# 64 experts with resident down-weights, addressed by a TensorE register; eight linear experts split over two engines; three steps of the last stage on GpSimd

### What does this kernel compute?

```python
def _L1_ffn_ref(x, expert_sel, keys, values):          # 64 experts, 4 kept
    xf = x.reshape(-1, d)
    sel = jax.nn.sigmoid(xf @ expert_sel.T)
    sel_val, sel_idx = jax.lax.top_k(sel, 4)
    gates = jnp.zeros((N, 64)).at[jnp.arange(N)[:, None], sel_idx].set(sel_val)
    h = jnp.einsum('nd,kde->nke', xf, keys)
    return jnp.einsum('nke,kev->nv', jax.nn.relu(h) * gates[:, :, None], values)

def _L2_ffn_ref(x, Wr, Wi, Wo):                        # 8 linear experts, 2 kept
    topk_p, topk_i = jax.lax.top_k(jax.nn.softmax(xf @ Wr, axis=-1), 2)
    ...                                                # hmix: x @ Wi[e] of the kept e
    ...                                                # o: hmix @ Wo[e] of the kept e
    return jnp.sum(o * topk_p[:, :, None], axis=1)

def _L3_ffn_ref(x, w1, b1, w2, b2):                    # the last stage
    # bitlinear: rmsnorm, round rows of x to 8 bits, weights to -1, 0, 1, product, scale back, bias
    h = jax.nn.gelu(bitlinear(x, w1, b1), approximate=False)
    return bitlinear(h, w2, b2)

x = x + _L1_ffn_ref(_layernorm(x), ...)
x = x + _L2_ffn_ref(_layernorm(x), ...)
x = x + _L3_ffn_ref(_layernorm(x), ...)
```

### What does the change do?

64 experts: all down-weights are loaded into SBUF (4 MB, eight DMAs) at the stage's start; only up-weights are loaded for each block; TensorE loads four registers a chunk from the table and addresses the down-weights by them; the load ring is released after the up-product instead of the down-product. Linear experts: experts 0 to 3 are added by VectorE as before, experts 4 to 7 are scaled by ScalarE, summed by GpSimd and added to x once a group; six instead of four result banks. Last stage: normalising, the rounding of x and the residual add go to GpSimd. For room in SBUF, two weights of an earlier stage are released after it, and the one-hot ring is halved.

```diff
 def ffn_linear_experts(p, name):
+                    def scale_experts(g, a, b, first):
+                        if b == 0:
+                            act.wait_ge(*gates_ready.at(g, 1))
+                        act.wait_ge(*y_psum.at(g, ORDER.index((b, 1)) + 1))
+                        if not (first and b < 2):
+                            act.wait_ge(*sum_steps.at(g, b - 1))
+                        for e in range(4):
+                            last = nc.scalar.activation(scaled[:, b % 2, e, :], bank_of(g, b, 1)[:, batch(e)], ACT.Copy,
+                                                        scale=gates[:, a, b, 4 + e:5 + e])
+                        last.then_inc(scaled_ready.sem, 1)
...
+                        pool.wait_ge(*scaled_ready.at(g, b + 1))
+                        nc.gpsimd.tensor_tensor(halves[:, b % 2], scaled[:, b % 2, 0:2, :], scaled[:, b % 2, 2:4, :], ALU.add)\
+                            .then_inc(sum_steps.sem, 1)
+                        pool.wait_ge(*sum_steps.at(g, b + 1))
+                        nc.gpsimd.tensor_tensor(sums[:, b, :], halves[:, b % 2, 0, :], halves[:, b % 2, 1, :], ALU.add)\
+                            .then_inc(sums_ready.sem, 1)
...
-                        add_experts(g, 0)
-                        add_experts(g, 4)
+                        add_experts(g, a, 0)
                         if not last:
                             chain = router.begin(dve, g + 1, L_BANK)
-                        row_statistics(p, dve, g, added, 8 * G)
+                        add_experts(g, a, 2)
                         if not last:
-                            router.finish(dve, g + 1, chain, gates[:], gates_ready)
+                            router.finish(dve, g + 1, chain, gates[:, 1 - a], gates_ready)
+                        add_sums(g)
+                        row_statistics(p, dve, g, sums_added)
 def ffn_sigmoid_experts(p, name):
+    LOADS = 8
-        x_in, w_in = t("x_in", [128, X_RING, GT]), t("w_in", [128, X_RING, PER_CHUNK, 256])
+        x_in, w_in = t("x_in", [128, X_RING, GT]), t("w_in", [128, X_RING, PER_CHUNK, 128])
+        values_w = t("values_w", [128, E * 128])
...
+                for i in range(LOADS):
+                    part = slice(i * E * 128 // LOADS, (i + 1) * E * 128 // LOADS)
+                    sp.dma_start(values_w[:, part], ins["L1_ffn_values"][:, part]).then_inc(weights_in.sem, 16)
...
-                            sp.wait_ge(*once(down_psum, n - X_RING + 1))
+                            sp.wait_ge(*once(up_psum, n - X_RING + 1))
...
+                column = [[pe.alloc_register(f"{name}_column_{i}_{k}") for k in range(PER_CHUNK)] for i in range(3)]
+                def expert(n, k):
+                    return ds(pe.snap(column[n % 3][k], min_val=0, max_val=(E - 1) * 128), 128)
                 def turn(n):
+                    pe.load(column[n % 3], table[0:1, n // CHUNKS, PER_CHUNK * (n % CHUNKS):PER_CHUNK * (n % CHUNKS + 1)])
...
-                        last = mm(Y_BANK[n % 2][:, batch(k)], lhsT=relu[:, n % T_RING, batch(k)], rhs=w_in[:, n % X_RING, k, 128:256], start=True, stop=True)
+                        last = mm(Y_BANK[n % 2][:, batch(k)], lhsT=relu[:, n % T_RING, batch(k)], rhs=values_w[:, expert(n, k)], start=True, stop=True)
 def quantised_ffn(p, name, out):
+            @block.gpsimd
+            def _(pool):
+                def normalised(g, first=False):
+                    if not first:
+                        pool.wait_ge(*h_psum.at(g - 1, 1))
+                    nc.gpsimd.memset(carry[:], 0.0)
+                    for b in range(G):
+                        one = ds(g * G + b, 1)
+                        nc.gpsimd.tensor_scalar(xn[:, batch(b)], rows_of_x(p, g, b), p.rstd[:, one], p.shift[:, one],
+                                                ALU.mult, ALU.add).then_inc(xn_ready.sem, 1)
+                def scaled(g):
+                    pool.wait_ge(*q_steps.at(g, 5))
+                    nc.gpsimd.memset(carry[:], 0.0)
+                    for b in range(G):
+                        nc.gpsimd.tensor_scalar(xn[:, batch(b)], xn[:, batch(b)], scale[:, b:b + 1], ROUND, ALU.mult, ALU.add)\
+                            .then_inc(xn_scaled.sem, 1)
+                def add_rows(g):
+                    pool.wait_ge(*added_steps.at(g, G))
+                    nc.gpsimd.tensor_tensor(rows_of_x(p, g, 0, G), rows_of_x(p, g, 0, G), y[:], ALU.add).then_inc(x_done.sem, 1)
+                def body(g, a, left):
+                    if left >= 2:
+                        normalised(g + 2)
+                        scaled(g + 2)
+                    add_rows(g)
...
                 def quantise_x(g):
-                    normalise(p, dve, g, xn, xn_ready)
...
-                    for b in range(G):
-                        v.tensor_scalar(xn[:, batch(b)], xn[:, batch(b)], scale[:, b:b + 1], ROUND, ALU.mult, ALU.add).then_inc(q_steps.sem, 1)
...
-                    v.tensor_tensor(rows_of_x(p, g, 0, G), rows_of_x(p, g, 0, G), y[:], ALU.add).then_inc(x_done.sem, 1)
```

More of the change, by code:

```diff
@@ L161, in weight @@
         return p.w[name], ins[src or name]
+    p.weight = weight
     square = ["L0_attn_WQ", "L0_attn_WK", "L0_attn_WV", "L0_attn_WO", "L0_xattn_w_q", "L0_xattn_w_k",
@@ L200, in load_all @@
     p.w["L3_V"] = sb(p, ctx, "w_L3_V", [128, 128])
-    for n, shape in (("L0_ffn_W1", [128, 8, 256]), ("L0_ffn_W2", [128, 8, 2, D]), ("L2_ffn_WiT", [128, 8, 128]),
+    for n, shape in (("L2_ffn_WiT", [128, 8, 128]),
                      ("L2_ffn_Wo", [128, 8, D]), ("L3_ffn_w1T", [128, 512]), ("L3_ffn_w2T", [128, 512])):
@@ L249, in _, with place_weights @@
                 tables.vector(dve)
+FIRST_ONLY = (("L0_ffn_W1", [128, 8, 256]), ("L0_ffn_W2", [128, 8, 2, D]))
+def place_weights(p, ctx, named):
+    for n, shape in named:
+        p.w[n] = sb(p, ctx, "w_" + n, shape)
+        p.later.append((p.w[n], p.inputs[n]))
 def load_later(p, sp):
@@ L257, in load_later @@
     sp.wait_ge(w_in.sem, 16 * len(p.later))
+    p.later = []
 def clear_slots(p, sp):
@@ L1128, in ffn_linear_experts, with bank_of, every_group @@
     E = 8
-    xn_ready, xnT_psum, xnT_ready, y_psum, added, gates_ready = p.plan(
-        xn_ready=G, xnT_psum=1, xnT_ready=1, y_psum=2 * G, expert_added=2 * G * 4, gates_ready=1)
+    xn_ready, xnT_psum, xnT_ready, y_psum, added, scaled_ready, sum_steps, sums_ready, sums_added, gates_ready = p.plan(
+        xn_ready=G, xnT_psum=1, xnT_ready=1, y_psum=2 * G, expert_added=G * 4, experts_scaled=G, expert_sum_steps=G,
+        expert_sums_ready=G, expert_sums_added=1, gates_ready=1)
     prep, product = p.plan(stage_prepared=0, product_psum=0)
-    Y_BANK, L_BANK, M_BANK = p.bank[0:4], p.bank[7], p.bank[6]
+    Y_BANK, L_BANK, M_BANK = p.bank[0:6], p.bank[7], p.bank[6]
     ORDER = [(0, 0), (1, 0), (0, 1), (1, 1), (2, 0), (3, 0), (2, 1), (3, 1)]
+    def bank_of(g, b, i):
+        return Y_BANK[(2 * G * g + ORDER.index((b, i))) % 6]
+    def every_group(units):
+        for g in range(NG):
+            units(g, g % 2, 1, g == 0, g == NG - 1)
     with ExitStack() as ctx:
@@ L1137, in ffn_linear_experts @@
         wi, wo, wio = w["L2_ffn_WiT"], w["L2_ffn_Wo"], t("wio", [128, E, D])
-        gates = t("gates", [128, G, E])
+        gates = t("gates", [128, 2, G, E])
+        scaled, halves, sums = t("scaled", [128, 2, 4, D]), t("halves", [128, 2, 2, D]), t("sums", [128, G, D])
         router = Router(p, ctx, name, E, 2)
@@ L1165, in units @@
                         front(g, a, True)
-                    for n in range(2 * G if steps else 0):
+                    for n in range(2 * G):
                         b, i = ORDER[n]
-                        if not (first and n < 4):
-                            pe.wait_ge(*added.at(g, 8 * ((n - 4) // 2) + 8))
-                        nc.tensor.matmul(Y_BANK[(2 * b + i) % 4][:], lhsT=xnT[:, a, batch(b)],
+                        if n == 6 and not last:
+                            front(g + 1, 1 - a, False)
+                        if not (first and n < 6):
+                            h, m = (g, n - 6) if n >= 6 else (g - 1, n + 2)
+                            free = ORDER[m]
+                            if free[1]:
+                                pe.wait_ge(*scaled_ready.at(h, free[0] + 1))
+                            else:
+                                pe.wait_ge(*added.at(h, 8 * (free[0] // 2) + 7 + free[0] % 2))
+                        nc.tensor.matmul(bank_of(g, b, i)[:], lhsT=xnT[:, a, batch(b)],
                                          rhs=wio[:, 4 * i:4 * i + 4, :].rearrange("p e d -> p (e d)"),
                                          start=True, stop=True).then_inc(y_psum.sem, 1)
-                    if steps and not last:
-                        front(g + 1, 1 - a, False)
-                all_groups(pe, units, 1)
+                every_group(units)
             @block.scalar
@@ L1179, in units, with copy @@
                 def units(g, a, steps, first, last):
```

(118 more changed lines are left out.)

3 lines of the change are left out of this document (removed).

### What does the profiler show before the change?

One profiled execution on the slowest core, in us unless ns is written; L12 is line 12 of the kernel. 1 busy time (PEld: TensorE's weight loads), 2 busy tenths in 40 slices (PEclk: granted clock), 3 DMA queues, 4 the chain that ended last, 5 costly groups with the idle time before them and its releaser, 6 DMA issues. The chain is left out here.

```text
span 2946.4 us, 59576 instructions
## 1 busy us (share of the span) xinstructions
PE 2336.7 (79%) x16936; PEld 1538.5 (52%) x16940; DVE 2122.1 (72%) x6540; ACT 1543.9 (52%) x6573; POOL 990.2 (34%) x1122
## 2 busy tenths in 40 slices
PE   5999798989998974277608888999758888799845
PEld 3666455557775553276504445666325555466633
DVE  6787899978886767423436767887778888566688
ACT  4777566653333431033207896777007777565556
POOL 4444444520000002763576655553005555000000
PEclk9999999999998975599958999999779999899966
DMA  6300000000000010299810000000000000000000
GB/s 216 141 1 1 23 23 22 22 1 1 1 1 1 0 58 16 93 357 342 286 50 1 1 1 23 16 15 8 0 0 2 2 1 1 22 15 14 8 8 22
DMA packets 93061, 133.69 MB, mean 45 GB/s; under 512 B 15568, under 2 KB 51984, under 8 KB 92560
## 3 DMA queue, kind: packets, MB, share of 16 engines
q1 hardware_dynamic: 75408, 97.46, 9.9%
q0 software_dynamic: 8192, 16.79, 1.8%
q10 hardware_dynamic: 9216, 16.78, 1.5%
HBM read 86.94 MB, written 44.04 MB: 44 GB/s over the span
## 5 line engine op out<-in xcount | busy, mean ns | idle before, releaser
L734 ACT ACTIVATE L0x_probs<-bank,L0x_nmax 128x128 f32<-128x128 f32 x512 | 180.8, 368 | 115.5 <-DVE L0x_nmax L775 115.4
L734 ACT ACTIVATE L3a_probs<-L3a_scored,L3a_nmax 128x128 f32<-128x128 f32 x512 | 198.9, 390 | 77.6 <-POOL L3a_nmax L559 75.0
L734 ACT ACTIVATE L0a_probs<-bank,L0a_nmax 128x128 f32<-128x128 f32 x512 | 180.8, 371 | 77.2 <-DVE L0a_nmax L781 71.6
L734 ACT ACTIVATE L2x_probs<-bank,L2x_nmax 128x128 f32<-128x128 f32 x512 | 180.7, 370 | 73.8 <-DVE L2x_nmax L781 72.9
L2073 ACT ACTIVATE L2a_probs<-bank,L2a_nmax 128x128 f32<-128x128 f32 x512 | 179.7, 419 | 27.7 <-DVE L2a_nmax L2116 23.8
L577 POOL TENSOR_TENSOR L0x_kmask<-L0x_kT,L0x_scaled_mask 128x512 f32<-128x512 f32 x128 | 130.6, 1043 | 145.3 <-DVE L0x_kT L825 107.5
L577 POOL TENSOR_TENSOR L0a_kmask<-L0a_kT,L0a_scaled_mask 128x512 f32<-128x512 f32 x128 | 129.3, 1040 | 133.6 <-DVE L0a_kT L827 101.5
L577 POOL TENSOR_TENSOR L2x_kmask<-L2x_kT,L2x_scaled_mask 128x512 f32<-128x512 f32 x128 | 129.3, 1040 | 115.3 <-DVE L2x_kT L825 98.9
L1331 POOL DMA_INDIRECT L1f_got<-slot_y,L1f_rows x128 | 121.1, 946 | 103.4 <-DMA slot_y<-L1f_y 63.3
L1990 POOL TENSOR_TENSOR L2a_vmask<-L2a_v,L2a_temperature 128x512 f32<-128x512 f32 x128 | 130.9, 1044 | 74.4 <-PE bank L2007 67.5
L1535 DVE COPY L1f_y<-bank 128x512 f32<-128x512 f32 x64 | 43.8, 689 | 153.9 <-PE bank L1402 153.9
(11 more groups left out here) (672 smaller groups left out, 6825.4 us busy)
## 6 DMA issues: line engine op xcount, KB each, us to landing
L1f_w_in<-L_ffn_kv SPq DMA_DIRECT2D x256, 128.0 KB
slot_x<-zeros SPq DMA_DIRECT2D x64, 256.0 KB, 3.4
L1f_x_in<-slot_x SPq DMA_DIRECT2D x64, 256.0 KB
slot_y<-L1f_y ACTq DMA_DIRECT2D x64, 256.0 KB, 4.4
x_res<-x SPq DMA_DIRECT2D x4, 512.0 KB, 5.6
w_L_ffn_W<-L_ffn_W SPq DMA_DIRECT2D x2, 1024.0 KB, 6.1
L0x_ctxT<-ctx_T SPq DMA_DIRECT2D x8, 256.0 KB, 3.0
L0x_mask_q<-mask_qk SPq DMA_DIRECT2D x8, 256.0 KB, 3.3
```

The source lines that it names most:

```text
L734: done = nc.scalar.activation(probs[:, u % 4, batch(c)], src[:, batch(c)], ACT.Exp, bias=nmax[:, b, h:h + 1], accum_out=rsum[:, b, h:h + 1])
```

### How long did it take before?

| | us |
|---|---|
| median of three runs | 2936.29 (2933.51 to 2936.5) |
| profiled execution | 2948.26 |
| its span | 2946.4 |
| PE busy in the span | 2336.7 (79%) |
| DVE busy | 2122.1 (72%) |
| ACT busy | 1543.9 (52%) |
| POOL busy | 990.2 (34%) |

### What happened to the run time?

Run time went down by 1.5%.

| | before | after |
|---|---|---|
| median | 2934.9 us (4 runs) | 2895.14 us (4 runs, 2892.28 to 2905.6) |
| profiled span | 2946.4 us | 2891.4 us |
| ratio | | 0.985, 95% interval 0.9828 to 0.9873 |

The account below looks back on a forecast made before the run. Each changed stage had its own limit: DMA then TensorE (64 experts), VectorE (linear experts), VectorE then ScalarE (last stage). Gains of 29 + 32 + 4 = 65 us gave 2871 us, range 2838 to 2905.

Parts of the forecast that it names:

- the step that failed: 64-expert stage: DMA engines full, TensorE the closer limit once 256 KB a chunk go; 2.85 us a chunk, about 29 us.
- the figure of 2.85 us: 64-expert stage: expected time of a chunk after the change, 0.45 us less for each of 64.
- the forecast's own figure of about 2.6 us for DMA alone: 64-expert stage: chunk time that DMA alone would allow, somewhat more because weight packets shrink to half their length.
- TensorE's register loads: 64-expert stage, way to slower: over 1.9 us each, unhidden; chunk 4.4 us, kernel near 2970 us; chance of slower 0.04.
- The gathers carry the gain through: End of 64-expert stage: GpSimd's second 64 gathers keep their length after the last store, so the gain passes whole.
- Linear experts: Linear-expert stage: VectorE sets the pace; half of 32 multiply-adds leave, one add returns; 4 us a group, 32 us.
- Last stage: Last stage: moving 2.7 us from VectorE to GpSimd uncovers ScalarE at once; 0.5 us a group, 4 us.

### Why was the prediction right in its sign and range, and too high by 25 of 65 us?

**The main cause of the measured outcome.** Of the 39.8 us, about 35 come from the linear experts and the last stage: these two alone measured 35.5 us. The resident down-weights alone measured 5.1 us (by the interval of the ratio, 0 to 10 us), because the 64-expert chunks were paced by SyncE's issuing, five DMA issues and a register load a chunk, back to back in 3.30 us before and 3.19 us after, and the change leaves that work as it was. Of the 201 us from 1245 to 1446 us SyncE waited for a free slot of the load ring only 1.7 us. With the x loads issued by ScalarE instead, the changed kernel took 2868.19 us, 73.4 us below the kernel before on the same chip, at 2.84 us a chunk instead of 3.19.

**64 experts: the step that failed.** The prediction read a DMA share of 1.02 and 1.01 as the one limit, took away a quarter of a chunk's bytes, named TensorE as the next limit and expected 2.85 us a chunk, 29 us in all. The DMA engines were nearly full and did get relief: the share fell to 0.88 to 0.93. But they did not set the pace even before the change. With only the x loads moved to ScalarE's queue, the kernel before gained 19.5 us, and its DMA engines rose from 346 to 370 GB/s over the same 50 us. SyncE's queue was never priced: it worked back to back at 3.3 us a chunk before the change, and stands at 3.19 us after it. What the sum should have asked is which engine comes next within 0.2 us, and the timeline of SyncE has the answer. With loads of half the rows, fewer bytes and a longer issue (469 against 333 ns), the kernel lost about 31 us. That tells issuing from bandwidth most clearly.

That the figure of 2.85 us came near the 2.84 us measured with the x loads on ScalarE's queue is chance: that mean holds a wait of ScalarE of 9.4 us for scattered rows. Without such a wait, from 1250 to 1300 us, the chunk took 2.65 us with a DMA share of 1.05 and TensorE busy 87% of the time. So beyond the issuing the DMA engines come next and not TensorE, as the forecast's own figure of about 2.6 us for DMA alone had it.

**TensorE's register loads.** The prediction feared them as the way to a slower kernel, at over 1.9 us each. They cost nothing that shows: with the data there TensorE ran one chunk in 2.44 us, against 2.45 before, and its waits are for up-weights to land (43.5 us of its idle time from 1245 to 1446 us). In the kernel with the x loads on ScalarE's queue, which has the same register loads, TensorE is busy 20.00 us of the 20 from 1240 to 1260 us, at 172 operations.

**The gathers carry the gain through.** The prediction said that the second half's gathers keep their length. Right: the last began at 1541.3 us before and at 1531.6 us after, which is the chunks' 7.4 us and, for nearly all the rest, the 2.1 us by which the stage starts earlier.

**Linear experts.** It forecast 32 us by moving 16 of 32 multiply-adds a group to ScalarE and taking one add back. The stage went from 140.4 to 108.0 us, 32.4 us. ScalarE's scaling took 374 ns and GpSimd's adds 724 and 453 ns, and neither set the pace. That the totals agree so closely is in part chance. The forecast took 15.3 us for a group; its rows give more (160 multiply-adds of 32 a group in 90 us are 18 us, and 16.3 with the 17 that the view lists in another group), and from one group's normalising to the next it was 16.4 us before and 11.3 us after. That is 5.1 us a group and not 4, and the stage's two ends gave part of it back. Two terms were not in the sum. The multiply-adds waited for TensorE's banks before, 9.4 us of 90 or 1.7 us a group, and no longer do; whether the split or the six banks did that was not tried. And beside GpSimd's adds VectorE's normalising took 502 ns on average instead of 342, about 0.6 us a group.

**Last stage.** It forecast 4 us because ScalarE would be uncovered at once. The stage gained 5.1 us. The sum for it was loose, and its closeness is in part chance. It counted the table loads on top of ScalarE's busy time, but from 2860 to 2930 us ScalarE is busy 54.68 us where its groups sum to 46.9 us without the table loads and to 59.7 us with them, so the busy time held them. It took 12.8 us for a group; from one group's last product to the next it was 13.6 us before and 12.3 us after. That is over 1.2 us a group where 0.5 were forecast, and the stage's two ends took part of it back. ScalarE was at 78%, not at its limit; after the change it is at 83% and VectorE at 84%, and the groups wait on one another. GpSimd's add takes 1267 ns where VectorE's took 692, and the last of them stands at the stage's end.

The Trainium skill, "DMA: Bandwidth & Descriptors", section "Issuing engines are not separate DMA queues", says that issuing from several engines "will only save the time on the sequencer it takes to initiate the DMA, which is usually small relative to the DMA itself". The first half agrees with the runs: moving the x loads to another queue saved issue time and no bytes. The second half does not carry over to this stage: an issue of 333 to 440 ns is short, but five of them and a register load were the pace, and saving one brought about 22 us. The Trainium skill, "DMA: Bandwidth & Descriptors", section "Latency and other measured facts", puts a floor of about 600 ns under a `tensor_load`. The gaps between the x issue and the first weight issue, in which the registers are loaded, come near it and go somewhat below: 0.49 us at least, 0.61 us in the mean over 64 chunks.

### What carries over to other kernels?

When a change takes bytes off full DMA engines, look at the issuing queue before counting the gain: if the next issue follows the last within 0.05 us and hardly ever waits for a ring slot, the issues are a limit of their own, and only fewer issues or another queue moves it. Two limits within 5 to 10% of each other look like one in a busy share (here 1.02 with the DMA engines not yet the limit, 1.05 with them as the limit); taking work from the farther one alone gains next to nothing, and taking it from the nearer one gains no more than the distance between them. A wait that a trace puts down to a DMA means "landed late", which can be "issued late".

### What did the runs show of the hardware that was not expected?

- A load of 64 rows of 512 bytes occupied SyncE's issue for a median of 469 ns, one of 128 rows for 333 ns; the x loads beside it went from 440 to 577 ns as well. Halving a transfer by rows slowed the kernel by about 31 us. The reason is open.
- TensorE loaded four registers from SBUF and addressed four moving operands by them in each chunk without a visible cost: 2.44 us of work a chunk against 2.45 us without them, and 20.00 of 20 us busy where the data was there.
- In the linear experts some VectorE operations on SBUF data took longer while GpSimd added: normalising 502 instead of 342 ns, a 128x32 product 330 instead of 191 ns, while the multiply-adds that read a bank stayed at 338 ns. The median of the normalising stayed at 342 ns and the longest rose to 728, so some operations took longer and others did not. With the 64-expert change alone, where GpSimd adds nothing in this stage, it took 337 to 349 ns. That GpSimd's adds are the cause was not tried by themselves.
